# A graph layer on eight cores: in the last block, every second transfer issued by GpSimd

**Profiler page.** One profiled execution on the slowest core, in us unless ns is written; L12 is line 12 of the kernel. 1 busy time (PEld: TensorE's weight loads), 2 busy tenths in 40 slices (PEclk: granted clock), 3 DMA queues, 4 the chain that ended last, 5 costly groups with the idle time before them and its releaser, 6 DMA issues.

```text
span 117.4 us, 1668 instructions; the slowest of 8 cores (115.5 to 117.4 us)
## 1 busy us (share of the span) xinstructions
PE 83.6 (71%) x700; PEld 41.7 (36%) x700; DVE 81.7 (70%) x98; ACT 11.9 (10%) x23; POOL 1.3 (1%) x13
## 2 busy tenths in 40 slices
PE   0000005999999999996796699986668927889991
PEld 0000003132421333331121336843335916768770
DVE  0000948968859589999999969399982478747842
ACT  4000282030030320000000021000002000010000
POOL 4000000000000000000000000000000000000000
PEclk9999999999999999999999999999999999999999
DMA  3969999999999999999999999999999999999700
GB/s 89 265 213 355 310 317 328 328 335 331 345 328 347 335 356 342 338 356 324 359 327 340 343 346 340 352 321 335 346 352 327 338 340 350 340 300 298 266 14 11
DMA packets 5910, 36.07 MB, mean 307 GB/s; under 512 B 912, under 2 KB 1680, under 8 KB 2448
## 3 DMA queue, kind: packets, MB, share of 16 engines
q1 hardware_dynamic: 5760, 35.92, 91.5%
q10 hardware_dynamic: 144, 0.07, 0.3%
HBM read 35.72 MB, written 0.26 MB: 306 GB/s over the span
## 4 chain that ended last, share of the span: by engine, by line
DMA 53%; DVE 33%; ACT 4%; PE 4%; issue 4%; DVEq 0%; SPq 0%
DMA ring<-adj 43%; DVE acc L313 11%; DMA x_sb<-x 9%; DVE h L272 4%; DVE neg_mean L270 4%; DVE var L280 4%; DVE h L292 3%; ACT sq L215 3%; PE agg L378 2%; PE quarters L395 1%; DVE rstd L287 1%; ACT std L220 1%; DVE corr L290 1%; DVE neg_mean L271 1%; DVE rstd L291 1%
## 5 line engine op out<-in xcount | busy, mean ns | idle before, releaser
L378 PE MATMUL agg<-ring,h 128*64 128x128 f32 (+2 forms) x512 | 62.6, 383 | 10.3 <-DMA ring<-adj 10.2
L378 PEld LDWEIGHTS agg<-ring,h 128*64 128x64 f32 x512 | 31.7, 137 | 42.1 <-issue 21.7
L313 DVE TENSOR_TENSOR acc<-acc,ring 128x2048 f32<-128x2048 f32 (+5 forms) x20 | 42.2, 2112 | 5.5 <-DMA ring<-adj 4.0
L424 PE MATMUL h_tr<-ident,h 128*128 128x128 f32 x4 | 1.1, 428 | 19.0 <-DVE h L292 19.0
L270 DVE TENSOR_REDUCE neg_mean<-x_sb 128x16 f32<-128x1024 f32 (+1 forms) x5 | 5.0, 998 | 11.8 <-DMA x_sb<-x 11.8
L313 DVE TENSOR_TENSOR acc<-ring 128x2048 f32<-128x2048 f32 (+2 forms) x4 | 9.2, 2291 | 4.9 <-DMA ring<-adj 4.9
L395 PE MATMUL quarters<-ring,ones 128*32 128x512 f32 (+1 forms) x62 | 10.4, 560 | 0.5 <-ACT quarters_sb L243 0.5
L243 ACT COPY quarters_sb<-quarters 128x128 f32<-128x128 f32 (+2 forms) x4 | 1.5, 372 | 68.5 <-PE quarters L395 68.5
L424 PEld LDWEIGHTS h_tr<-ident,h 128*128 128x128 f32 x4 | 0.7, 217 | 19.0 <-issue 19.0
L280 DVE TENSOR_REDUCE var<-sq 128x16 f32<-128x1024 f32 (+1 forms) x5 | 5.0, 1004 | 3.4 <-ACT sq L215 3.4
L215 ACT ACTIVATE sq<-h 128x1024 f32<-128x1024 f32 (+1 forms) x5 | 4.4, 886 | 25.5 <-DVE h L272 25.5
(11 more groups left out here) (31 smaller groups left out, 19.6 us busy)
## 6 DMA issues: line engine op xcount, KB each, us to landing
ring<-adj SPq DMA_DIRECT2D x12, 1280.0 KB, 28.3
ring<-adj SPq DMA_DIRECT2D x14, 1024.0 KB, 24.2
x_sb<-x SPq DMA_DIRECT2D x1, 2048.0 KB, 11.0
ring<-adj SPq DMA_DIRECT2D x1, 768.0 KB, 27.5
ring<-adj SPq DMA_DIRECT2D x1, 576.0 KB, 26.2
ring<-adj SPq DMA_DIRECT2D x2, 256.0 KB, 18.8
ring<-adj SPq DMA_DIRECT2D x1, 448.0 KB, 24.9
ring<-adj SPq DMA_DIRECT2D x1, 320.0 KB, 23.3
```

The source lines that it names most:

```text
L313: nc.vector.tensor_tensor(acc[b][:, 0:width(i)], so_far, loaded(i), ALU.add).then_inc(loads_added, upto - counted[0])
L378: last = nc.tensor.matmul(agg[b][half * D:(half + 1) * D, 0:W], h[:, tile * D:(tile + 1) * D], loaded(i)[:, t * W:(t + 1) * W], start=(til ...
L424: last = nc.tensor.transpose(h_tr[:, m * P:(m + 1) * P], h[:, m * P:(m + 1) * P], ident[:, :])
```

**Timings so far.**

| | before |
|---|---|
| median of 2 runs | 119.11 us (118.94 to 119.27) |
| the profiled execution's own time | 119.26 us |
| its span on the slowest core | 117.4 us (cores: 115.5 to 117.4) |
| PE, DVE, ACT, POOL busy | 83.6, 81.7, 11.9, 1.3 us |
| queue q1 (SyncE's), share of 16 DMA engines | 91.5%, 35.92 MB |
| chain that ended last, shares | DMA 53%, DVE 33%, ACT 4%, PE 4%, issue 4% |

**Reference program.**

```python
# x: (8192, 64) f32, adj: (8192, 8192) f32 of zeros and ones, W: (64, 128) f32
h = jnp.maximum(_layernorm(x, axis=-1), 0.0)
deg = jnp.sum(adj, axis=1, keepdims=True)
nb_agg = adj @ h / jnp.maximum(deg, 1.0)
out = jnp.concatenate([h, nb_agg], axis=1) @ W.T
return x + jax.nn.relu(out)
```

**Patch.** Of the last block's ten transfers the second, fourth, sixth, eighth and tenth (12, 7, 4, 3 and 2 tiles) are issued by GpSimd, on the same waits, each with a semaphore of its own. SyncE issues the other thirty, with the semaphores that they had.

```diff
+        alternate = at[LAST][1::2]
+        pool_landed = {i: sem(f"pool_landed{i}") for i in alternate}
+
+        def landing(i):
+            return pool_landed[i] if i in alternate else slot_landed[i % SLOTS]
+
         def landed(i):
+            if i in alternate:
+                return pool_landed[i], 16
             return slot_landed[i % SLOTS], 16 * (i // SLOTS + 1)
...
+        def issue_loads(engine, mine):
+
+            for i in mine:
+                if i >= SLOTS:
+
+                    engine.wait_ge(loads_used, i - SLOTS + 1)
+                if i >= SLOTS + all_added[0]:
+
+                    engine.wait_ge(loads_added, i - SLOTS + 1)
+                engine.dma_start(loaded(i), in_dram(i)).then_inc(landing(i), 16)
...
-            for i in range(len(loads)):
-                if i >= SLOTS:
-
-                    sp.wait_ge(loads_used, i - SLOTS + 1)
-                if i >= SLOTS + all_added[0]:
-
-                    sp.wait_ge(loads_added, i - SLOTS + 1)
-                sp.dma_start(loaded(i), in_dram(i)).then_inc(slot_landed[i % SLOTS], 16)
+            issue_loads(sp, [i for i in range(len(loads)) if i not in alternate])
...
                 nc.gpsimd.memset(pick[i * Q:i * Q + 1, :], 1.0).then_inc(consts_ready, 1)
+            issue_loads(pool, alternate)
```

**After the run.** New time over old: 1.0386, so slower.

| | before | after |
|---|---|---|
| median | 118.92 us (118.61 to 120.17, 10 runs) | 123.60 us (123.04 to 126.24, 11 runs) |
| ratio, 95% interval | | 1.0386 (1.0342 to 1.0429): slower |
| the profiled execution's own time | 119.26 us | 126.24 us |
| its span by core | 115.5 to 117.4 us | 119.6 to 121.5 us, and 124.4 on core 0 |

The ratio goes by the fast executions, and the profiled one of after was a slow one, whose core 0 ran part of its last block at the lower TensorE clock and stands apart.

What follows compares the result with a forecast made beforehand. The prediction took the single transfer queue as the first bound, TensorE right behind. Later loads cost 5.0 us, closed waits give back 0.7: +4.3 on 119.1 makes 123.4 us, 8 times in 10 within 119.8 to 125.0.

Steps and rivals of the forecast that it cites:

- Both queues share the DMA engines, and the five transfers land early: GpSimd's five transfers skip SyncE's backlog and land within some microseconds of issue, instead of 27.5, 24.9 and 16.2 us.
- The five are issued as early as before: The last block's five transfers moved to GpSimd are issued on the same waits, as early as under SyncE.
- Older loads land later by the bytes that pass, about 5.0 us: SyncE's older transfers land later by the bytes overtaking them; the last block's first load up to 5.4, about 5.0 us.
- The last block's first load released TensorE at 103.52 us: At the last block's start, TensorE waited for that block's first load, so the load's delay of about 5.0 us counts.
- Packed work gives back 0.7 us: TensorE's last block, nearly packed for 10.5 us, closes up small waits for VectorE; 0.7 us allowed for all.
- GpSimd's issuing is off the path: GpSimd is idle when it issues the five transfers, so its cost of issuing adds nothing to the time.

**Why the prediction was right.**

The main cause: three transfers of the last block, 1.51 MB, were taken out of the queue in which they had stood behind older loads, landing 21 to 27.5 us after issue, and on a queue of their own they passed those loads and landed 8 to 11 us after issue. TensorE takes the loads in order, so data that came early served nothing, while VectorE's add of the third block's last load began 4.1 us later and the last block 4.2 us later, in the median of the cores. Measured were 118.92 us before and 123.60 after; the forecast was 123.4 us, and slower. With ScalarE in GpSimd's place the kernel took 123.18 us, with GpSimd's transfers cut to 16 KB 118.75 us, with only the 12-tile transfer on GpSimd 121.13 us, and with the semaphores alone 118.76 us, against 118.82 us of before beside these four.

- *Both queues share the DMA engines, and the five transfers land early.* Right, though slower than "some microseconds" suggests: 11.3 us for the 768 KB, where they took 27.5 us before. In 76 to 90 us GpSimd's queue had 25.7% of the engines' time on one core. The Trainium skill, page "DMA: Bandwidth & Descriptors", section "Queues, rings and completion order", says that each DMA engine goes round the queues that have work for it, a packet at a time; the trace agrees in that neither queue waited for the other to empty, and no run here shows the single turns.
- *The five are issued as early as before.* This held for the first two. On core 6 the other three were issued 2.6, 3.4 and 4.3 us later than before, as their waits are for the use of older loads, which had become late themselves.
- *Older loads land later by the bytes that pass, about 5.0 us.* The mechanism was right, and so was the size for the load that was meant, the last block's first: it landed 5.1 us later in the median of the cores. On core 6, 26 of the 28 tiles had landed ahead of it, 1.70 MB or 5.0 us at 340 GB/s. The third block's last load was passed by 23 tiles, 1.51 MB or 4.4 us at 340 GB/s.
- *The last block's first load released TensorE at 103.52 us.* This step failed. The row read was that of a weight load; the multiplication behind it had waited 0.48 us for ScalarE's copy, on all eight cores, and that copy follows, by 3.9 us of VectorE, TensorE and ScalarE work, from the third block's last load. The load that was named had already lain there for 0.9 us in the median of the cores, and this 0.9 us had to be used up before its delay could count. The change did use it up: passed by three tiles more on core 6, this load was delayed by 5.1 us in the median of the cores and the other by 4.1, so that after the change both release TensorE at nearly the same time, and on four of eight cores the multiplication names the load. That the sum hardly felt the wrong choice is luck.
- *Packed work gives back 0.7 us.* The term was too large. From its first work on the last block to its last multiplication TensorE took 10.1 us in the median core in both kernels; in the slowest core of before, from which the term was taken, it was 10.49 us, and on the same core of after 10.1 us. In the other trace with all transfers on SyncE, where only the semaphores were new, the median core took 10.5 us. So nothing to 0.4 us was given back in the median core.
- *GpSimd's issuing is off the path.* Right: its five issues took 0.54 to 0.68 us each, and with small transfers the same issues left the time at 118.75 us.

How well the two sizes hold can't be said to better than about 1 us from single traces. The last block starts 4.2 us later than in the trace of before, and 5.2 us later than in the trace with new semaphores alone, a kernel of the same time. The spans of many executions lie between: that of the median core went from 116.0 us (19 executions of before) to 120.9 us (12 of after), 4.9 us, and in the profiled execution of before it was 116.4 us. So the trace of before makes the delay look small, and the 0.5 us between its 4.2 us and the measured 4.68 us is within what single traces differ by.

**What to carry to other kernels.**

A queue with a long backlog keeps the order in which the consumer wants its data. Here, moving later transfers to a second queue gave them a part of the engines at once, and the earlier ones paid by the bytes that passed. Before splitting, look at the time from issue to landing: 25 us, where the stream moves 768 KB in 2.3 us, is a queue, not latency, and what stands ahead in it is what will be delayed. A wait must be read on each instruction that could have ended it: a weight load and the multiplication behind it may name different releasers, and only the later one is on the path. A load that is not the last to come still has a margin, 0.9 us here, and a change that delays it by that much more than the others makes it the last.

**What the runs showed of the hardware.**

The second queue's part of the engines was much the same whether GpSimd issued by software or ScalarE by hardware: 25.7% on one core against 23.1% and 26.0% on two cores in 76 to 90 us, and over the eight cores 768 KB landed in 10.6 to 11.7 us against 10.2 to 10.7 us. Why it got about a quarter and not a half, no run here shows.

With the older loads late, TensorE waited longer for single transfers, and its granted clock fell to its lower level, 1.2 GHz, for some stretches; in the profiled execution of before, all eight cores had a mean of 1.000. Core 6 after, stretches of its time with PE, PEld, DVE, ACT and POOL busy, the mean granted clock, DMA share and GB/s:

```profile
90.00:100.00 10.00, 6.30 (x94) 4.87 (x90) 4.01 (x8) 0.65 (x2) 1.07 (x2) 1.00 0.99 342
100.00:107.00 7.00, 6.51 (x100) 6.04 (x104) 4.53 (x2) 0.43 (x2) 0.54 (x1) 0.76 0.98 322
107.00:117.00 10.00, 9.98 (x179) 8.37 (x175) 7.16 (x10) 0.27 (x1) 0.00 (x0) 1.00 0.26 88
```

TensorE had waited 2.19 us for a load before that stretch, and 64 multiplications took 5.38 us there, where two times 32 took 1.97 us each before. It cost core 6 nothing that the rows show: 2.35 us lay between the start of VectorE's add and TensorE's next work in both kernels. On core 0 the lower clock fell into the last block, after a wait of 1.47 us: 56 multiplications took 4.94 us instead of 3.28, 1.66 us on its path.
